# Routed output by blocks of tokens, silu at the start of the kernel, and the experts' spreads with 128 rows in rounded f32

## The chip, the cores and the metric

The kernel runs on the 8 cores of one Trainium2 chip. Four cores share one sequence of the batch and compute most of it four times over; each returns its own 256 of 1024 tokens. The metric is the device time in microseconds of the slowest core. On a core, TensorE (PE) multiplies, VectorE (DVE), ScalarE (ACT) and GpSimd (POOL) work on tiles, and SyncE (SP) issues most transfers.

## What is computed

Two transformer layers with a modulated LayerNorm in front of each part: a decayed 16-head attention, a routed attention and a routed MLP in the first layer, a selective scan and a routed expert sum in the second. The change touches the modulation, the output product of the routed attention, the residual behind it, and the weights of the last expert sum:

```python
mod = (_silu(L0_c) @ L0_wmod).reshape(L0_c.shape[0], 6, 1, -1)
h = _layernorm(x, axis=-1) * (1 + ca) + sa
...
attn_out = jnp.einsum('bth,ehc,bte->btc', attn, o_proj, rw)
hs = x + attn_out
n2 = _layernorm(hs, ln2_w, ln2_b)
...
moe_out = jnp.einsum('btei,eic,bte->btc', inter, w2, rw2)
return hs + moe_out
...
combined = jnp.einsum('te,eth->th', w, y)
```

There are 8 experts, 1024 tokens on a core, and 128 channels everywhere here; `rw` holds a weight for every token and expert.

## The kernel before

Activations lie with channels on the 128 partitions and tokens along the row (`m.xC`, `m.hC`, 1024 columns). The kernel is a row of blocks; in a block each engine runs its own list of instructions, held together by semaphores, and a barrier ends the block. Nothing of a later block starts before all engines have left the one before.

The first block (`load_and_constants`) issues four transfers on SP's queue: x, the weight tile `m.att` (1037 KB, with the modulation's weights and the two vectors `c` in it), a row of scalars, and the mixer's weights. The second block is the first LayerNorm. It turns x in eight pieces to tokens on partitions (L389), takes mean and variance on VectorE (L418, L421), the root on ScalarE (L466), its reciprocal and a shift on VectorE (L427, L430), normalises chunks 0 and 2 on VectorE (L436) and chunks 1 and 3 on ScalarE (L473), turns them back (L403), and puts them out with scale and bias (L480, L456). These are the modulation's: silu of `c` on ScalarE (L261), four small products on PE (L255), two steps on VectorE (L292, L293). They stand behind the second reciprocal in the lists of ScalarE and VectorE, so the puts wait for them.

The attention follows. Its Pool list ends with `gating_constants`, which makes selecting rows `m.sel_e` (24 rows of 8 x 128, in bf16) by a memset and three selects (L619). In the next block, `attention_output`, Pool clears and casts them into `m.sel_r` (L1266) and then takes the low parts of three weight tiles (L1244), while VectorE ends with two products per half of x (L1316: two SBUF inputs and a column) ahead of two LayerNorms.

`routed_output` goes through 16 steps, 8 experts for each half of the tokens. In a step PE spreads an expert's weights over 128 partitions (L1603, rounded f32), VectorE multiplies the attention's output by them (L1936), and PE adds the product with that expert's 128 columns of `op` into one bank (L1917, f32). VectorE adds each half to `m.hC` (L1929), and a LayerNorm follows. `routed_mlp` starts with the gate; PE computes the first eight hidden products (L105 to L107, three passes of rounded f32 each) into three banks that gelu on ScalarE empties (L2025), while VectorE works on the gate's weights. At the end the residual `m.hC` is added on VectorE.

In the last block, `expert_sums`, PE runs hidden products (L2615) and sums (L2622), both f32 with 256 columns, and one spread for an expert (L2627, 24 rows in bf16). Pool only scales the shared expert there.

## Time and profile before

| what | us |
|---|---|
| median of the 3 runs shown (lowest, highest) | 575.48 (565.62, 593.43) |
| the profiled execution | 565.7 |
| span of its slowest core, core 1 | 563.9 |
| spans of the other cores | 558.0 to 560.1 |
| busy on core 1: PE, DVE, ACT, POOL | 467.1, 418.8, 364.3, 249.3 |

Busy times are averages over stages that different engines bound. A stage is judged by what ends last in it: the wait in front of the last engine's instructions. All trace times below are microseconds from the span's start on core 1.

### The profile page before, as it was taken

To read this page: it belongs to the slowest core of one execution; us is meant where nothing else is said; L and a number is where in the kernel's file an instruction comes from. 1 tells how busy PE (TensorE), PEld (TensorE's weight loads), DVE (VectorE), ACT (ScalarE), POOL (GpSimd) and SP (SyncE) were. 2 spreads that over 40 slices of the span, in tenths; PEclk is the share of its full clock that TensorE was granted. 3 is DMA by queue.
4 is the path that set the end of the run, shared out by engine and by line. 5 is a ranking of instruction groups with operands and counts; after the bars stand their busy time and mean duration, and the time that the engine had idled before them with its cause. 6 is when DMAs were issued, how large, how long until landed. Compare 5 with 4: busy or idle time off the path is not lost. (4 is left out here: it accounts for less than half of the span.)

```text
span 563.9 us, 10120 instructions; the slowest of 8 cores (558.0 to 563.9 us)
## 1 busy us (share of the span) xinstructions
PE 467.1 (83%) x3452; PEld 287.9 (51%) x3452; DVE 418.8 (74%) x880; ACT 364.3 (65%) x649; POOL 249.3 (44%) x440
## 2 busy tenths in 40 slices
PE   3916998999999999876899899789879856547897
PEld 2601443434433443355688675558665645436675
DVE  4589987998999898267788646647789799994523
ACT  4571787888888888855632460467377499983642
POOL 4257888688678768460000000004203398970200
PEclk9965999999999999999999999989999787997999
DMA  5047834854330000000000000000090000000000
GB/s 146 15 104 202 257 93 116 249 191 134 105 87 1 3 2 2 2 1 1 1 1 0 1 1 2 0 1 0 2 342 1 0 2 0 0 3 0 1 0 10
DMA packets 9444, 29.29 MB, mean 52 GB/s; under 512 B 2480, under 2 KB 3376, under 8 KB 9008
## 3 DMA queue, kind: packets, MB, share of 16 engines
q1 hardware_dynamic: 7804, 26.33, 15.6%
q10 hardware_dynamic: 1204, 1.77, 1.1%
q0 software_dynamic: 384, 0.53, 0.4%
q8 instruction: 28, 0.46, 0.3%
q14 instruction: 24, 0.20, 0.1%
HBM read 23.38 MB, written 5.24 MB: 51 GB/s over the span
## 5 line engine op out<-in xcount | busy, mean ns | idle before, releaser
L1180 ACT ACTIVATE attention_arena<-bank 128x512 f32<-128x512 f32 x256 | 140.7, 596 | 37.5 <-PE bank L1032 29.0
L1161 DVE CUSTOM_DVE_ANT_0 attention_arena<-bank,attention_arena 128x1024 f32<-128x1024 f32 x128 | 149.6, 1221 | 6.4 <-PE bank L1019 5.9
L944 POOL TENSOR_TENSOR attention_arena<-attention_arena 128x256 f32<-128x256 f32 x128 | 76.7, 613 | 24.6 <-DVE attention_arena L1161 23.4
L1098 PE MATMUL bank<-attention_arena 128*32 128x256 f32 x1024 | 81.6, 391 | 0.4 <-ACT attention_arena L1180 0.2
L1976 POOL TENSOR_TENSOR scaled_low<-ffn_tile,scaled_high 128x512 fp32r<-128x512 f32 x8 | 10.4, 1296 | 141.5 <-ACT scaled_high L2038 141.5
L1019 PE MATMUL bank<-attention_arena 64*128 64x512 bf16 x256 | 51.3, 399 | 19.9 <-DMA attention_arena<-k_parts 14.0
L2491 POOL TENSOR_TENSOR mixer_arena<-mixer_arena 128x1536 f32<-128x1536 f32 x15 | 51.5, 3442 | 6.0 <-ACT mixer_arena L2419 6.0
L114 PE MATMUL bank<-ident 128*128 128x128 f32 x340 | 44.9, 284 | 0.1
L114 PEld LDWEIGHTS bank<-ident 128*128 128x128 f32 x340 | 42.9, 200 | 3.4 <-issue 2.4
L1068 PE MATMUL bank<-attention_arena 51*128 51x256 bf16 x384 | 37.7, 274 | 2.8 <-ACT attention_arena L1180 1.3
L1032 PE MATMUL bank<-ident,attention_arena 128*128 128x128 f32 x256 | 38.2, 283 | 0.0
L1098 PEld LDWEIGHTS bank<-attention_arena 128*32 128x32 f32 x1024 | 20.3, 108 | 34.6 <-ACT attention_arena L1180 23.2
L2433 ACT ACTIVATE bank<-mixer_arena 128x1024 f32<-128x1024 f32 x32 | 34.5, 1111 | 4.1 <-DVE mixer_arena L2473 4.1
L1032 PEld LDWEIGHTS bank<-ident,attention_arena 128*128 128x128 f32 x256 | 27.2, 141 | 15.8 <-ACT attention_arena L1180 12.4
L1068 PEld LDWEIGHTS bank<-attention_arena 51*128 51x128 bf16 x384 | 11.0, 94 | 44.1 <-ACT attention_arena L1180 32.5
L2375 PE MATMUL bank<-ident,mixer_arena 128*128 128x128 f32 x64 | 11.6, 310 | 25.7 <-DVE mixer_arena L2473 25.7
L2465 DVE CUSTOM_DVE_ANT_0 mixer_arena<-bank,mixer_arena 128x768 f32<-128x768 f32 x32 | 30.6, 958 | 2.3 <-ACT bank L2433 0.9
L1019 PEld LDWEIGHTS bank<-attention_arena 64*128 64x128 bf16 x256 | 12.5, 94 | 32.5 <-DMA attention_arena<-q_parts 12.4
L1603 PE MATMUL bank<-rounded_rwT,rounded_sel_e 128*128 128x512 f32 x48 | 23.7, 514 | 2.2 <-ACT rounded_rwT L1416 0.9
L2694 DVE TENSOR_TENSOR ex_tmp<-ex_tmp,bank 128x512 f32<-128x512 f32 x16 | 10.3, 684 | 18.2 <-PE bank L2627 17.7
L1121 DVE CAST attention_arena<-bank 3x512 bf16<-3x512 f32 x16 | 11.0, 689 | 17.0 <-PE bank L1042 17.0
L2659 ACT ACTIVATE ex_tmp<-bank,late 128x256 f32<-128x256 f32 x36 | 14.7, 474 | 13.4 <-PE bank L2615 13.3
(388 smaller groups left out, 1007.4 us busy)
## 6 DMA issues: line engine op xcount, KB each, us to landing
late<-exp_w SPq DMA_DIRECT2D x1, 4694.5 KB, 17.4
attention_arena<-q_parts SPq DMA_DIRECT2D x32, 96.0 KB
ffn_tile<-ffn_w SPq DMA_DIRECT2D x1, 3072.0 KB, 14.5
attention_arena<-before_folded SPq DMA_DIRECT2D x8, 144.0 KB
attention_arena<-k_parts SPq DMA_DIRECT2D x24, 48.0 KB
att_tile<-att_w SPq DMA_DIRECT2D x1, 1037.0 KB, 8.0
attention_arena<-q_parts SPq DMA_DIRECT2D x16, 64.0 KB
attention_arena<-q_folded SPq DMA_DIRECT2D x7, 144.0 KB
```

Source lines behind the costliest of these rows:

```text
L114: m.nc.tensor.matmul(out[:, 0:P], m.ident[:, :], m.ident[:, :], start=True, stop=True)
L944: nc.gpsimd.tensor_tensor(own(k), own(k), t.rowmax[:, k % 32:k % 32 + 1].broadcast_to([P, 2 * P]), ALU.subtract).then_inc(z.lowered, 1)
L1019: mm = nc.tensor.matmul(score[k % 2][:, h * SUP:(h + 1) * SUP], t.q[g % 2][rows, e, u % 2, i * P:(i + 1) * P], t.k[g % 2][rows, e, u % 2, ...
L1032: mm = nc.tensor.transpose(tile[:, (2 * q + i) * P:(2 * q + i + 1) * P], own(k)[:, s * P:(s + 1) * P], m.ident[:, :])
L1068: mm = nc.tensor.matmul(tiles[tile_of(b, e) % 3][:, q * 2 * P:(q + 1) * 2 * P], t.kf[g % 2][rows, q, keys:keys + P], t.qf[rows, g % 2, q, ...
L1098: mm = nc.tensor.matmul(pv[32 * h:32 * (h + 1), :], t.vstat[g % 2][:, j, h, :], t.probsT[:, b % PROBS, h // 2, h % 2, :], start=(s == 0), ...
L1161: nc.vector.tensor_tensor_reduce(weighted(k), score[k % 2][:, :], t.decay[:, start:start + T], 1.0, NEG, ALU.mult, ALU.max, t.rowmax[:, k ...
L1180: nc.scalar.activation(t.probsT[:, b % PROBS, e].rearrange("p q t -> p (q t)"), tiles[tile_of(b, e) % 3], ACT.Exp).then_inc(z.emptied, 1)
L1603: return m.nc.tensor.matmul(out, m.sel_r[:, e * P:(e + 1) * P], m.rwT_full[:, s * SUP:(s + 1) * SUP], start=True, stop=True)
L2433: nc.scalar.activation(dA[h][:, :], t.span[:, h, :], ACT.Exp, scale=t.A[:, h * DS + n:h * DS + n + 1]).then_inc(z.decayed, 1)
L2465: nc.vector.tensor_tensor_reduce(g, dA[h][:, 0:LEAD], g, 1.0, 0.0, ALU.mult, ALU.add, t.carry[:, at:at + 1]).then_inc(z.folded, 1)
L2491: ins = nc.gpsimd.tensor_tensor(t.g[:, n % GB, :, FEW:T], over_halves(t.Bs[:, n % BB, FEW:T]), t.u[:, :, FEW:T], ALU.mult)
```

## The change

Silu: the vectors `c` and the first two blocks of the modulation's weights move to the front of the weight tile and come with a transfer of their own (258 columns, 132 KB) on ScalarE's queue in the first block. ScalarE preloads silu's table there, computes silu ahead of the first root and then loads the root's table. VectorE takes the products behind the second statistics, ahead of the first reciprocal; PE waits for them ahead of the first back transpose.

Routed output: for each block of 128 tokens PE multiplies the attention's output with four experts' columns at once, twice, so tokens are on partitions and a routing weight is one number per partition. ScalarE scales the first four experts' tiles, VectorE scales the other four and adds them in, and two more additions fold four tiles to one (`m.sums`). `m.hC` is left as it is; the LayerNorm's raw transposes become two accumulating products with the identity (the residual and the sums), and `routed_mlp` adds the sums into its output bank by eight more products.

Selecting rows: they are no longer made in the attention's list, but in place, with 128 rows in f32, by `expert_rows`: in `attention_output` instead of the cast, and again in `expert_sums`, whose spreads and bias product now use 128 rows, the spread in rounded f32. Pool's first scaled tile is waited for by ScalarE ahead of the weights' copies.

The core of the diff (lines removed from `routed_output` are in the listing above):

```diff
@@ -63,9 +63,10 @@
 
 
 ATT_COLS, ATT_W = columns([
-    ("wq", D), ("wk", D), ("wv", D), ("wo", D), ("wmod0", 6 * D), ("wmod1", 6 * D), ("c", 2 * B),
+    ("c", 2 * B), ("wmod0", 6 * D), ("wq", D), ("wk", D), ("wv", D), ("wo", D), ("wmod1", 6 * D),
     ("bq", 1), ("bk", 1), ("bv", 1), ("bo", 1), ("ln1w", 1), ("ln1b", 1), ("ln2w", 1), ("ln2b", 1),
     ("smha_sim", E), ("moe_sim", E)])
+FIRST_COLS = 2 * B + 2 * D
 FFN_COLS, FFN_W = columns([
     ("qp", E * D), ("kp", E * D), ("vp", E * D), ("w1", E * D), ("w2", E * D), ("op", E * D)])
 FIRST_SPLIT, SECOND_SPLIT = ("qp", "kp", "vp"), ("w1", "w2")
...
@@ -212,9 +212,14 @@
         @block.sync
         def _(sp):
             sp.dma_start(m.xC[:, :], m.x_in).then_inc(m.x_loaded, 16)
-            sp.dma_start(m.att[:, :], m.att_in).then_inc(m.att_loaded, 16)
+            sp.dma_start(m.att[:, FIRST_COLS:ATT_W], m.att_in[:, FIRST_COLS:ATT_W]).then_inc(m.att_loaded, 16)
             sp.dma_start(m.row[:, :], m.row_in.partition_broadcast(P)).then_inc(m.att_loaded, 16)
             sp.dma_start(m.mix[:, :], m.mix_in).then_inc(m.mix_loaded, 16)
+
+        @block.scalar
+        def _(act):
+            act.dma_start(m.att[:, 0:FIRST_COLS], m.att_in[:, 0:FIRST_COLS]).then_inc(m.first_loaded, 16)
+            nc.scalar.preload_act_table(ACT.Silu)
 
         @block.gpsimd
         def _(pool):
@@ -257,8 +262,9 @@
         return mm
 
     def silu_on_scalar(self, act):
-        act.wait_ge(self.m.att_loaded, 32)
+        act.wait_ge(self.m.first_loaded, 16)
         self.m.nc.scalar.activation(self.silu_c, self.m.a("c"), ACT.Silu).then_inc(self.silu_ready, 1)
+        self.m.nc.scalar.preload_act_table(ACT.Sqrt)
 
     def ready_on_scalar(self, act):
         act.wait_ge(self.ready, 1)
...
         nc, m, ln, mod = self.m.nc, self.m, self.m.ln, self.mod
         for s in range(self.chunks):
             if ready is not None:
                 ready(pe, s)
             for j in range(self.blks):
                 at = s * self.width + j * P
-                mm = nc.tensor.transpose(self.raw(s)[:, j * P:(j + 1) * P], self.src[:, at:at + P], m.ident[:, :])
+                to = self.raw(s)[:, j * P:(j + 1) * P]
+                if turn is None:
+                    mm = nc.tensor.transpose(to, self.src[:, at:at + P], m.ident[:, :])
+                else:
+                    mm = turn(pe, s * self.blks + j, to)
             mm.then_inc(ln.raw_T, 1)
         if mod is not None:
             mod.first_on_tensor(pe)
         else:
...
@@ -439,6 +449,8 @@
 
         statistics(0)
         statistics(1)
+        if mod is not None:
+            mod.first_on_vector(dve)
         invert(1)
         invert(0)
         normalise(0)
@@ -450,7 +462,6 @@
             normalise(2)
             if mod is not None:
                 mod.squares_on_vector(dve)
-                mod.first_on_vector(dve)
             dve.wait_ge(ln.out_T, self.c_in + 3)
             for out in self.outs:
                 ins = nc.vector.tensor_scalar(out[:, self.cut(2)], self.back(2), self.scale, self.bias, ALU.mult, ALU.add)
@@ -480,6 +491,8 @@
                 ins = nc.scalar.activation(out[:, self.cut(s)], self.back(s), ACT.Identity, bias=self.bias, scale=self.scale)
             ins.then_inc(ln.put_act, 1)
 
+        if mod is not None:
+            mod.silu_on_scalar(act)
         root(0)
         root(1)
         normalise(1)
...
     step(nc.gpsimd.affine_select(out=m.causal[:, :], in_=m.causal[:, :], compare_op=ALU.is_ge, fill=NEG,
                                  base=0, pattern=[[-1, P]], channel_multiplier=1))
-    for part in range(NPART):
-        step(nc.gpsimd.affine_select(out=m.sel_e[:, :, :], in_=m.sel_e[:, :, :], compare_op=ALU.not_equal,
-                                     fill=1.0, base=-part * E, pattern=[[-1, E], [0, P]],
-                                     channel_multiplier=1))
     nc.gpsimd.iota(m.countdown[:, :], pattern=[[-1, E]], base=E, channel_multiplier=0,
                    allow_small_or_imprecise_dtypes=True)
     nc.gpsimd.memset(m.one_at_e[:, E:E + 1], 1.0)
     step(nc.gpsimd.tensor_copy(m.causal16[:, :], m.causal[:, :]))
+
+
+def expert_rows(m, pool):
+
+
+    nc, step = m.nc, m.pool.on(pool)
+    rows = m.sel_r[:, :].rearrange("p (e c) -> p e c", e=E)
+    step(nc.gpsimd.memset(m.sel_r.bitcast(F32)[:, :], 0.0))
+    for part in range(NPART):
+        step(nc.gpsimd.affine_select(out=rows, in_=rows, compare_op=ALU.not_equal, fill=1.0, base=-part * E,
+                                     pattern=[[-1, E], [0, P]], channel_multiplier=1))
 
 
 def spreading_rows(m, pool, first, count):
@@ -1260,10 +1278,8 @@
     with nc.Block() as block:
         @block.gpsimd
         def _(pool):
-            step = m.pool.on(pool)
             nc.gpsimd.memset(m.rwT_full.bitcast(F32)[:, :], 0.0)
-            step(nc.gpsimd.memset(m.sel_r.bitcast(F32)[:, :], 0.0))
-            nc.gpsimd.tensor_copy(m.sel_r[0:NPART * E, :], m.sel_e.rearrange("p e c -> p (e c)"))
+            expert_rows(m, pool)
             low_weights(m, pool, FIRST_SPLIT, z.w_high)
 
         @block.tensor
...
                 m.nC = n2
+                m.rw = turned[:, 3 * N:3 * N + NBLK * E].rearrange("p (k e) -> p k e", e=E)
+                m.sums = turned[:, 2 * N:3 * N].rearrange("p (k c) -> p k c", k=NBLK)
...
@@ -1889,54 +1909,66 @@
 def routed_output(m, tmp, norm):
 
 
+
     nc = m.nc
...
+    z = semaphores(m.sem, "ro_", ("product", "scaled", "taken", "folded"))
+    HALF = E // 2
+    Y = lambda k, i: m.bank[2 + k % 2][:, i * SUP:(i + 1) * SUP].rearrange("p (e c) -> p e c", e=HALF)
+    scaled = tmp[:, 0:2 * SUP].rearrange("p (u e c) -> p u e c", u=2, e=HALF)
+    taken = tmp[:, 2 * SUP:4 * SUP].rearrange("p (u e c) -> p u e c", u=2, e=HALF)
+    folded = tmp[:, 4 * SUP:4 * SUP + 4 * P].rearrange("p (u e c) -> p u e c", u=2, e=2)
+    assert HALF * D == SUP and D == P
     with nc.Block() as block:
         @block.tensor
         def _(pe):
...
+            def turn(pe, k, to):
+
+                pe.wait_ge(z.folded, 2 * (k + 1))
+                nc.tensor.matmul(to, m.hC[:, k * P:(k + 1) * P], m.ident[:, :], start=True, stop=False)
+                return nc.tensor.matmul(to, m.ident[:, :], m.sums[:, k, :], start=False, stop=True)
+
+            for k in range(NBLK):
+                for i in range(2):
+                    after(pe, (z.scaled, z.taken)[i], k - 1)
+                    nc.tensor.matmul(m.bank[2 + k % 2][:, i * SUP:(i + 1) * SUP], m.aC[:, k * P:(k + 1) * P],
+                                     ffn_columns(m, "op")[:, i * SUP:(i + 1) * SUP], start=True,
+                                     stop=True).then_inc(z.product, 1)
+            norm.on_tensor(pe, turn=turn)
 
         @block.scalar
         def _(act):
+            for k in range(NBLK):
+                act.wait_ge(z.product, 2 * k + 1)
+                after(act, z.taken, k - 1)
+                for e in range(HALF):
+                    ins = nc.scalar.activation(scaled[:, k % 2, e, :], Y(k, 0)[:, e, :], ACT.Copy, scale=m.rw[:, k, e:e + 1])
+                ins.then_inc(z.scaled, 1)
             norm.on_scalar(act)
 
         @block.vector
         def _(dve):
...
+            def fold(k):
+                dve.wait_ge(z.taken, k + 1)
+                nc.vector.tensor_tensor(folded[:, k % 2], taken[:, k % 2, 0:2, :], taken[:, k % 2, 2:4, :],
+                                        ALU.add).then_inc(z.folded, 1)
+
+            def finish(k):
+                dve.wait_ge(z.folded, 2 * k + 1)
+                nc.vector.tensor_tensor(m.sums[:, k, :], folded[:, k % 2, 0, :], folded[:, k % 2, 1, :],
+                                        ALU.add).then_inc(z.folded, 1)
+
+            for k in range(NBLK):
+                dve.wait_ge(z.product, 2 * k + 2)
+                dve.wait_ge(z.scaled, k + 1)
+                for e in range(HALF):
+                    ins = nc.vector.scalar_tensor_tensor(out=taken[:, k % 2, e, :], in0=Y(k, 1)[:, e, :],
+                                                         scalar=m.rw[:, k, HALF + e:HALF + e + 1],
+                                                         in1=scaled[:, k % 2, e, :], op0=ALU.mult, op1=ALU.add)
+                ins.then_inc(z.taken, 1)
+                if k:
+                    finish(k - 1)
+                fold(k)
+            finish(NBLK - 1)
             norm.on_vector(dve)
 
 
+                s, j = divmod(k, BLKS)
+                nc.tensor.matmul(acc(s)[:, j * P:(j + 1) * P], m.sums[:, k, :], m.ident[:, :], start=(j == 0), stop=False,
+                                 skip_group_check=True)
             pe.wait_ge(z.n_low, 1)
             for c in range(UPS_FIRST):
                 hidden(c)
...
+        m.rwTf_full, m.rwT_full, m.sel_r = tile("rwTf", OWN), tile("rwTr", OWN, F32R), tile("ex_sel", E * P, F32R)
+        m.rwTf, m.rwT = m.rwTf_full[0:NPART * E, :], m.rwT_full[0:NPART * E, :]
         norm = LayerNorm(m, m.x_own, m.hC, m.scale1(1, 4, 0), m.shift(1, 3, 0), tmp=0, tokens=OWN, arena=tile("ex_norm", 512))
...
-                nc.tensor.matmul(wB[e % 2], m.sel_e[:, e, :], m.rwT[:, 0:OWN], start=True, stop=True).then_inc(z.spread, 1)
+                nc.tensor.matmul(wB[e % 2], m.sel_r[:, e * P:(e + 1) * P], m.rwT_full[:, :], start=True,
+                                 stop=True).then_inc(z.spread, 1)
 
             norm.on_tensor(pe)
             for chunk in range(norm.chunks):
...
             spread_own(1)
-            nc.tensor.matmul(acc, m.l("bd")[0:NPART * E, :], m.rwTf[:, :], start=False, stop=False)
+            nc.tensor.matmul(acc, m.l("bd"), m.rwTf_full[:, :], start=False, stop=False)
...
+            act.wait_ge(z.shared_scaled, 1)
             gating.finish_on_scalar(act)
...
         @block.gpsimd
         def _(pool):
+            nc.gpsimd.memset(m.rwT_full.bitcast(F32)[:, :], 0.0)
+            nc.gpsimd.memset(m.rwTf_full[:, :], 0.0)
+            expert_rows(m, pool)
             pool.wait_ge(m.exp_loaded, 16)
-            nc.gpsimd.tensor_scalar(sbd, m.l("sbd"), SHARED, None, ALU.mult).then_inc(z.sbd, 1)
+            nc.gpsimd.tensor_scalar(sbd, m.l("sbd"), SHARED, None, ALU.mult)
             for c in range(PER_E):
                 pool.wait_ge(z.gelu, c + 1)
                 nc.gpsimd.tensor_scalar(scaled[:, c % XB, :], gelu[:, c % GELUS, :], SHARED, None,
```

## Rows read from the trace of the kernel before

**Rows 1.** Busy time by stage: stretch, us, engines' busy (instructions), PEclk, DMA share, GB/s.
```profile
338.60:357.50 18.90, 18.34 (x52) 9.44 (x52) 11.91 (x18) 1.28 (x1) 0.00 (x0) 1.00 0.01 1
```

**Rows 2.** Timeline, first LayerNorm: start us, us, engine, line, operation, count [idle before].
```profile
4.44 1.97 PE L389 MATMUL bank<-ident,xC 128*128 128x128 f32 x8 [4.44 <-DMA xC<-x_channels]
...
6.96 0.17 DVE L427 RECIPROCAL small<-small 128x2 f32<-128x2 f32 x1 [0.36 <-ACT small L466]
...
9.86 1.28 ACT L261 ACT_TABLE_LOAD   x1
...
10.07 0.16 DVE L430 SCALAR_TENSOR_TENSOR small<-attention_arena,small 128x2 f32<-128x2 f32 x1
...
11.41 1.01 PE L255 MATMUL bank<-small,att_tile 128*128 128x1 f32 x4 [5.01 <-ACT small L261]
...
12.65 0.17 DVE L293 TENSOR_SCALAR gsign<-mod 128x2 f32<-128x2 f32 x1
...
13.52 0.80 ACT L473 ACTIVATE attention_arena<-bank,small 128x128 f32<-128x128 f32 x2
```

**Rows 3.** Transfers: queue, count, KB each, median us from issue to landing.
```profile
att_tile<-att_w SPq DMA_DIRECT2D x1, 1037.0 KB, 8.0
...
xC<-x_channels SPq DMA_DIRECT2D x1, 512.0 KB, 3.7
```

**Rows 4.** Timeline, end of the attention and attention output, Pool and VectorE.
```profile
228.62 3.53 POOL L619 TENSOR_SCALAR_AFFINE_SELECT sel_e<-sel_e 24x1024 bf16<-24x1024 bf16 x3
...
229.98 0.98 DVE L307 TENSOR_SCALAR gsign<-mod 128x10 f32<-128x10 f32 x1
...
241.91 1.03 POOL L1266 CAST rounded_sel_e<-sel_e 24x1024 fp32r<-24x1024 bf16 x1
...
247.53 2.33 POOL L1244 TENSOR_TENSOR vp_low<-ffn_tile,vp_high 128x1024 fp32r<-128x1024 f32 x1
...
247.98 2.43 DVE L1316 SCALAR_TENSOR_TENSOR xC<-ffn_qkv,gate,xC 128x512 f32<-128x512 f32 x1
...
251.11 0.75 DVE L1316 SCALAR_TENSOR_TENSOR xC<-ffn_qkv,gate,xC 128x512 f32<-128x512 f32 x1 [0.70 <-ACT ffn_qkv L1334]
```

**Rows 5.** Timeline, routed output, TensorE.
```profile
349.17 0.79 PE L1603 MATMUL bank<-rounded_rwT,rounded_sel_e 128*128 128x512 f32 x1
...
350.25 0.79 PE L1603 MATMUL bank<-rounded_rwT,rounded_sel_e 128*128 128x512 f32 x1
...
354.14 2.74 PE L1917 MATMUL bank<-ffn_tile 128*128 128x512 f32 x6
```

**Rows 6.** VectorE's prices: groups by line and shape (busy us, mean ns), and a timeline row.
```profile
L436 DVE TENSOR_SCALAR raw<-bank,raw,small 128x128 f32<-128x128 f32 x12 | 4.4, 405 | 0.2
...
L1311 DVE TENSOR_TENSOR ffn_qkv<-bank,ffn_qkv 128x128 f32<-128x128 f32 x8 | 2.3, 292 | 0.3
...
L456 DVE TENSOR_SCALAR ffn_h<-bank,gsign,mod 128x256 f32<-128x256 f32 x1 | 0.5, 544 | 0.5 <-PE bank L403 0.5
...
254.05 0.73 DVE L436 TENSOR_SCALAR raw<-bank,raw,small 128x128 f32<-128x128 f32 x2
```

**Rows 7.** MLP: a timeline row of TensorE, and stretches as in rows 1.
```profile
373.45 0.50 PE L105 MATMUL bank<-n_low,w_high 128*128 128x512 f32 x1 [1.88 <-ACT gelu L2025]
...
374.40:375.40 1.00, 1.00 (x4) 0.81 (x3) 0.86 (x5) 0.60 (x1) 0.00 (x0) 0.50 0.09 16
...
376.40:377.40 1.00, 1.00 (x4) 0.75 (x3) 0.10 (x1) 0.32 (x2) 0.00 (x0) 0.50 0.00 0
```

**Rows 8.** Last block: two timeline rows, then the chain that ended last.
```profile
517.99 0.23 POOL L2679 TENSOR_SCALAR small<-late 128x1 f32<-128x1 f32 x1 [12.79 <-POOLq L2359]
...
519.95 0.16 DVE L430 SCALAR_TENSOR_TENSOR small<-ex_norm,small 128x1 f32<-128x1 f32 x1
...
538.33 0.21 PE bank L2627
...
542.19 0.21 PE bank L2627
```

More of the change, by code:

```diff
@@ L395, in on_tensor @@
         for s in range(self.chunks):
-            if mod is not None and s == self.chunks - 1:
+            if mod is not None and s == 0:
                 pe.wait_ge(mod.ready, 1)
@@ L1479, in __init__ @@
         self.rest, self.top_tmp = take(KE), take(6 * KE)
+        if kept is not None:
+            self.rw = kept
     def start_on_scalar(self, act):
@@ L2575, in expert_sums @@
     nc = m.nc
-    names = ("up", "gelu", "spread", "shared_scaled", "scaled", "used", "biased", "added", "stored", "sbd")
+    names = ("up", "gelu", "spread", "shared_scaled", "scaled", "used", "biased", "added", "stored")
     z = semaphores(m.sem, "ex_", names)
```

69 lines of the change are left out of this document (15 added, 54 removed).

## The prediction, made before the change was run

> **What bounds the kernel now.** I read the busy times by stage first, then the timeline of each place that the diff touches, then the list of lines by shape for prices, and last the chain of waits for the end. The stages follow one another through barriers, so each edit is worth what it does to the end of its own stage. In the routed output PE is busy 18.34 of 18.90 us [rows 1]: this stage is bound by TensorE. In the first LayerNorm ScalarE is the late one: it loads a table at 9.86 and only then does silu, and its last normalisation starts at 13.52 though the shift that it needs was made at 10.07 + 0.16 = 10.23 [rows 2]. The expert stage is paced by PE, 542.19 - 538.33 = 3.86 us for one expert [rows 8]. The attention in between is not touched; what comes before it moves it as a whole.
>
> **The change part by part.** All against the profiled execution: 565.7 us, of which 563.9 are the span of its slowest core. The runs shown have a median of 575.48, 9.8 us higher.
>
> *Silu first.* The table load (1.28) and silu leave the middle of the LayerNorm; the products of the modulation move behind the eight raw transposes, and VectorE takes them ahead of the first reciprocal. PE ends the transposes at 4.44 + 1.97 = 6.41; the small transfer now shares the DMA engines with x, which I price at 0.3 (below). From the start of the products to the end of the last vector step on them takes 12.65 + 0.17 - 11.41 = 1.41 [rows 2]. So the first reciprocal starts near 6.41 + 0.3 + 1.41 + 0.1 = 8.2 instead of 6.96: everything on VectorE is 1.25 later. The last shift is then there at 10.23 + 1.25 = 11.5, ScalarE is free after one put by about 11.8, and starts the last normalisation at 11.8 instead of 13.52. Less a little for PE I take **-1.6**. The small transfer has 132 KB; x, four times as large, lands 3.7 us after its issue, and the whole weight tile after 8.0 [rows 3]. If the small one lands with x, silu at 4.4 and the reload of the root's table (1.28) end at 5.9, and the first variance is not kept waiting. Its share of x's time is at most 3.7 x 132/512 = 1.0. The best case, no delay and no wait for the products on VectorE, is -2.9; the worst is the landing time of the large tile, worked out below as +1.8.
>
> *Rows made in place (attention output).* Pool's selecting rows leave the end of the attention, where they end at 232.15, long before the block behind the barrier, whose cast starts at 241.91 [rows 4]: nothing. They come back ahead of the three low parts of the weights: three selects of 1024 columns, 3.53 for three, for one cast of 1.03 [rows 4]. Pool's last low part thus ends 2.5 later, near 252.4. Behind it is VectorE: its product with two SBUF inputs (L1316) took 2.43 in its first call, until 250.41, half a microsecond past Pool's end (247.53 + 2.33 = 249.86), and 0.75 in its second, with Pool idle [rows 4]. That reads as a wait for Pool's instruction. With the new order the second product, starting at 251.11 before, meets the last low part and ends near 253.5 instead of 251.86, and the statistics stand behind it on VectorE: **+1.7**. Bounds: 0, if the instructions happen to interleave, and 2.5, the whole shift. The Trainium skill (SBUF — State Buffer, Who interferes with whom) says that a VectorE instruction with two SBUF inputs and a GpSimd instruction that reads SBUF exclude each other for a whole instruction; the trace agrees with 2.43 us, and it speaks against this part of the change.
>
> *Routed output.* Before, each of 16 steps is a spread and two passes of 0.43 ((2.74 - 0.59)/5), pitch 350.25 - 349.17 = 1.08, together 17.4 [rows 5]. After, 16 products of 512 columns in two passes, without spreads: 16 x 0.86 = 13.8, 1.72 for a block of tokens. Beside it ScalarE scales four tiles, 1.6 at the price of two of the normalisation, 0.80 [rows 2], and not more than PE's 1.72. VectorE does four scaled additions and two additions for a block. An addition of 128 columns is 0.292 alone, one with two pointers 0.405; I take 0.35 for one pointer. Two neighbours of 0.405 are done in 0.73, so they overlap by 0.08 [rows 6]. A block is then 4 x 0.27 + 0.21 + 0.35 (256 columns: 0.14 more, as between 128 and 256 in those rows) = 1.64, under PE's 1.72. First scaled block: 338.6 + 0.86 + 0.16 + 1.5 = 341.1; the last of eight starts 7 x 1.72 later, at 353.2; four additions and the three folding steps behind add 2.1: statistics from 355.3 instead of 357.5, -2.2. I take **-1.8** for semaphores between dependent steps. The other bound is no overlap at all and the dearest row: 4 x 0.405 + 0.29 + 0.43 = 2.34 a block, 341.1 + 18.7 + 0.3 = 360.1, or +2.6. The raw transposes become two products of two passes each; the first six blocks are turned while VectorE still folds, the last two cost some 4 x 0.11 each behind the fold, under the statistics of the first pair. ScalarE's table load, at the start of the stage before, follows its last scaling, under VectorE's last steps.
>
> *The sums in the MLP.* Eight products of 128 columns, two passes each, go on PE between the gate and the first hidden products: a pass of 512 columns takes 0.43 [rows 5], so one of 128 some 0.11, and 16 of them 1.8 us. Before, PE was idle for 1.88 us there, waiting for gelu [rows 7], so they are hidden; uncovered they would cost 1.8 less what gelu's table load still covers, at most 0.3. Right behind this idle stretch the granted clock is 0.50, the lower of its two levels (1.2 GHz), in three cuts of 1 us [rows 7]. With the gap filled PE goes on without idling, and I expect the higher level: half of three microseconds is 1.5, of which I take **-1.4**. Bounds: -1.5, and +0.3 if the clock falls all the same.
>
> *The experts' spreads.* A cycle of 3.86 holds 16 passes of 256 columns at 0.215, 3.44: the bf16 spread of 24 rows takes 0.42 [rows 5, 8]. A rounded spread of 512 columns took 1.08 - 0.86 = 0.22 in the routed output [rows 5]; one of 256 columns is no dearer: 0.21 saved for each of six, **-1.3**; the first two and the bias product stay out. Bounds: 0, and -2.5 if a spread cost nothing. Ahead of them Pool now makes the rows: three memsets (1536 columns, 1.6 us at a select's rate) and three selects of about 1.1 each, from Pool's start at 517.99 [rows 8] on, so the selects from about 519.6. The shift on VectorE (L430, two SBUF inputs) started at 519.95 [rows 8], within the first select, and would wait until about 520.8: **+0.85** on the chain to the gate. That a select blocks VectorE shows in the trace: a step on 10 columns takes 0.98 during the selects and ends with the second of three [rows 4]. Bounds: 0, and +2.6 if selects of 128 partitions in f32 cost as much as a low part, 2.33 [rows 4].
>
> Sum: -1.6 + 1.7 - 1.8 - 1.4 - 1.3 + 0.85 = -3.55; 565.7 - 3.5 = **562.2 us**. Each part is under 0.4% of the time, and they have both signs.
>
> **The rivals.**
> 1. *VectorE becomes the bound of the routed output.* For it: six vector instructions for a block of 128 tokens, where before 16 steps of one instruction served all eight; against it: the overlap in [rows 6]. The rest of the sum is -1.75, so it decides from +1.75 on, which is (357.5 + 1.75 - 341.4)/8 = 2.23 us a block. At 2.34: 565.7 - 1.75 + 2.6 = 566.6, slower than before.
> 2. *The clock falls all the same.* If TensorE's clock goes down from the gaps ahead of the MLP and not from this one, -1.4 becomes 0: 563.6. For it: the gate waits on ScalarE in front remain. Against it: the 0.50 follows straight on the 1.88 us.
> 3. *The small transfer is late.* If it lands with the large tile, 8.0 after an issue behind that of x, at about 9.2, silu and the reload of the table end at 10.7 and the first reciprocal starts near 11.7, 4.75 late instead of 1.25; the stage ends 3.5 later than forecast, +1.9: 562.2 + 3.5 = 565.7, no change. Against it: x lands 3.7 us after issue on the same engines.
> 4. *VectorE doesn't wait for Pool.* +1.7 and +0.85 vanish: 559.6. Against it: 2.43 in [rows 4].
>
> **How the numbers follow.** Chances: the forecast 0.50, rival 1 0.17, rival 2 0.18, rival 3 0.07, rival 4 0.08. The single execution lies between 559 and 567.5 by these cases. A set of runs can have its median above its best run: here 9.8 us, which on 562.2 gives 572. The range therefore goes from 558 to 573; the likeliest case alone has 560 to 565. A measurement of this kernel tells 2% (11.5 us) from no change. No case reaches it; 0.03 on either side is for costs that no row shows, and for runs whose clock differs by more than the change.
>
> **What would show it.** In the profile after: silu before 5.5 us and the last put of the first LayerNorm near 14.1; the second product of L1316's kind ending near 253.5 less 1.6; a routed output of about 16.7 us from its first product to the first statistics, with VectorE under 1.8 a block; PEclk 1.00 where it was 0.50 in the MLP; a cycle of about 3.65 per expert and a shift that waits for a select. I am wrong if the routed output is not shorter, if the MLP's clock still falls, or if the stages in between, where nothing is edited, move by more than the sum.

## The result and the profile after

The changed kernel takes 565.32 us (median of 20 runs, 560.72 to 581.22) against 569.69 us for the kernel before (20 runs): the ratio is 0.9939, with a 95% interval of 0.991 to 0.9968, or 3.5 us less. This ratio and all below are of the fast runs alone, without those in which the cores of a die ran longer at a lower clock, so they are not the quotients of the medians beside them. Timed once more on another occasion it was 0.9895 (0.9859 to 0.9931), 564.34 against 569.57 us. Both are under the 2% that I called a difference, and both are a gain.

The table gives stage lengths in us, taken from the traces of all eight cores. A stage runs from the first work named to the next (the routed output from the end of the last instruction ahead of it); "again" is a second profile of the same kernel (the last two experiments). The start is a mean over the cores, since it differs from core to core, and so is the attention; the rest are medians, and repeat to 0.05.

| stage | before | before again | changed | changed again |
|---|---|---|---|---|
| x landed, mean of cores | 4.88 | 4.85 | 6.36 | 6.40 |
| head projections start, mean | 16.47 | 16.45 | 15.64 | 15.64 |
| attention, first scores to end, mean | 197.7 | 200.5 | 200.5 | 200.7 |
| attention output to first statistics | 11.74 | 11.74 | 13.49 | 13.48 |
| routed output to first statistics | 19.17 | 19.17 | 16.60 | 16.60 |
| MLP, gate to copied weights | 13.17 | 13.17 | 11.58 | 11.57 |
| experts, transposes to copied weights | 12.33 | 12.33 | 12.92 | 12.95 |
| from there to the end | 33.57 | 33.57 | 31.49 | 31.48 (cores 4 to 7) |

In the last column the last row is that of four cores: on the other four the granted clock was 0.81 from there on, and the stretch took 37.5.

The edited stages add up to -0.8 + 1.75 - 2.57 - 1.6 + 0.6 - 2.1 = -4.7 us on a core whose clock had fallen in the MLP, -3.1 on one where it had not. The measured -3.5 lies between them; I had forecast -3.55. The attention, which nothing edits, is 2.8 us longer than in the profile that I read, and as long as in a second one of the same kernel.

The timeline of the changed kernel's first LayerNorm, on its slowest core (compare [rows 2]):

```profile
7.86 1.97 PE L397 MATMUL bank<-ident,xC 128*128 128x128 f32 x8 [7.86 <-DMA xC<-x_channels]
8.03 0.20 ACT L266 ACTIVATE small<-att_tile 128x2 f32<-128x2 f32 x1 [5.56 <-DMA att_tile<-att_w]
8.26 1.28 ACT L267 ACT_TABLE_LOAD   x1
...
11.03 0.17 DVE L437 RECIPROCAL small<-small 128x2 f32<-128x2 f32 x1
...
16.35 0.56 ACT L491 ACTIVATE attention_arena<-bank,mod,gsign 128x256 f32<-128x256 f32 x1 [0.75 <-PE bank L413]
```

x lands at 7.86, where it landed at 4.44 on the slowest core before, and the small transfer at 8.03. From x's landing on the stage is 9.2 to 9.4 us instead of 11.6; but on four of eight cores (0, 2, 5 and 6, one of each pair) x comes at 7.5 to 7.9, and there the head projections start between 0.2 earlier and 1.3 later than before.

The attention output, GpSimd and VectorE (compare [rows 4]):

```profile
244.29 3.56 POOL L642 TENSOR_SCALAR_AFFINE_SELECT rounded_sel_e<-rounded_sel_e 128x1024 fp32r<-128x1024 f32 x3
...
250.28 2.86 DVE L1332 SCALAR_TENSOR_TENSOR xC<-ffn_qkv,gate,xC 128x512 f32<-128x512 f32 x1
...
252.55 2.79 POOL L1262 TENSOR_TENSOR vp_low<-ffn_tile,vp_high 128x1024 fp32r<-128x1024 f32 x1
...
253.41 2.48 DVE L1332 SCALAR_TENSOR_TENSOR xC<-ffn_qkv,gate,xC 128x512 f32<-128x512 f32 x1 [0.27 <-ACT ffn_qkv L1350]
...
255.81 0.48 DVE L428 BATCH_NORM_STATS2 raw<-bank 128x6 f32<-128x128 f32 x2
```

The second product takes 2.48 instead of 0.75: it runs beside the last low part, as forecast, and the statistics stand behind it.

The routed output (compare [rows 5]), TensorE, VectorE and ScalarE:

```profile
342.65 13.97 PE L1933 MATMUL bank<-ffn_tile,ffn_a 128*128 128x512 f32 x32 [0.62 <-PEq L1810]
...
343.78 1.14 ACT L1944 ACTIVATE ffn_tile<-bank,raw 128x128 f32<-128x128 f32 x4 [1.44 <-PE bank L1933]
...
346.75 1.13 DVE L1964 SCALAR_TENSOR_TENSOR ffn_tile<-bank,raw,ffn_tile 128x128 f32<-128x128 f32 x4
347.79 0.28 DVE L1957 TENSOR_TENSOR raw<-ffn_tile 128x128 f32<-128x128 f32 x1
347.99 0.42 DVE L1952 TENSOR_TENSOR ffn_tile<-ffn_tile 128x256 f32<-128x256 f32 x1
348.46 1.12 DVE L1964 SCALAR_TENSOR_TENSOR ffn_tile<-bank,raw,ffn_tile 128x128 f32<-128x128 f32 x4
```

A block is 348.46 - 346.75 = 1.71 us on VectorE, as much as TensorE needs (13.97/8 = 1.75, its last end included): the two engines are even.

The MLP in stretches as in [rows 7], and the last block (compare [rows 8]):

```profile
370.00:372.00 2.00, 1.96 (x18) 1.70 (x18) 0.89 (x5) 1.43 (x3) 0.00 (x0) 1.00 0.03 8
372.00:374.00 2.00, 2.00 (x14) 1.72 (x13) 1.76 (x10) 1.57 (x3) 0.00 (x0) 1.00 0.00 0
374.00:376.00 2.00, 1.94 (x9) 1.28 (x8) 1.73 (x9) 1.92 (x5) 0.00 (x0) 1.00 0.00 0
376.00:378.00 2.00, 2.00 (x11) 1.65 (x10) 1.66 (x8) 1.75 (x4) 0.00 (x0) 1.00 0.00 0
```

```profile
517.70 3.56 POOL L642 TENSOR_SCALAR_AFFINE_SELECT ex_sel<-ex_sel 128x1024 fp32r<-128x1024 f32 x3
...
518.11 0.70 DVE L440 SCALAR_TENSOR_TENSOR small<-ex_norm,small 128x1 f32<-128x1 f32 x1
...
539.95 0.47 PE L2663 MATMUL bank<-rwTr,ex_sel 128*128 128x256 f32 x1
...
543.53 0.47 PE L2663 MATMUL bank<-rwTr,ex_sel 128*128 128x256 f32 x1
```

TensorE is busy throughout, and its clock stays at its higher level (1.00, 2.4 GHz) through the products that ran at 0.50 before (8.5 to 11 us behind the gate's start, here 376 to 378); the shift waits for a select (0.70 instead of 0.16); an expert's cycle is 543.53 - 539.95 = 3.58 instead of 3.86.

What the profile shows against all this is the attention, where the second group of heads waits for its keys. The row is TensorE's on core 5 of the changed kernel; the stretches have the columns of [rows 1], of that core and then of the kernel before's core 1:

```profile
92.08 0.39 PE L1037 MATMUL bank<-attention_arena 64*128 64x512 bf16 x2 [2.76 <-DMA attention_arena<-k_parts]
```

```profile
88.00:92.00 4.00, 1.24 (x16) 0.27 (x12) 1.69 (x4) 2.27 (x5) 3.56 (x14) 1.00 0.28 79
92.00:96.00 4.00, 3.92 (x31) 2.06 (x32) 2.42 (x4) 1.26 (x3) 3.00 (x7) 0.67 0.56 136
```

```profile
88.00:92.00 4.00, 2.12 (x28) 0.60 (x24) 2.03 (x5) 2.46 (x5) 3.56 (x13) 1.00 0.31 75
92.00:96.00 4.00, 4.00 (x48) 2.13 (x40) 3.10 (x6) 2.71 (x5) 3.68 (x10) 1.00 0.59 143
```

TensorE idles 2.76 us here, and behind it the clock is 0.67 at the mean of four microseconds, as it falls to its lower level (0.50) within them. In the changed kernel this happens on five cores, with idle times of 2.1 to 2.9 us; in the first profile of the kernel before no clock falls here, and no wait is over 1.8 us.

### The profile page after: what moved, and what is told of

Read it like the earlier page. It is cut to its first block and busy times, and to the rows that moved or that the text cites. A ratio compares the mean times of both kernels' runs of the same rounds, so it can differ in the third digit from the quotient of the medians.

```text
span 560.6 us, 10243 instructions; the slowest of 8 cores (555.5 to 560.6 us)
## 1 busy us (share of the span) xinstructions
PE 463.7 (83%) x3476; PEld 289.0 (52%) x3476; DVE 421.1 (75%) x910; ACT 373.5 (67%) x681; POOL 252.9 (45%) x444
## 3 DMA queue, kind: packets, MB, share of 16 engines
q1 hardware_dynamic: 7804, 26.20, 15.2%
## 5 line engine op out<-in xcount | busy, mean ns | idle before, releaser
L1050 PE MATMUL bank<-ident,attention_arena 128*128 128x128 f32 x256 | 39.9, 292 | 0.0
L1050 PEld LDWEIGHTS bank<-ident,attention_arena 128*128 128x128 f32 x256 | 28.7, 146 | 16.3 <-ACT attention_arena L1198 12.3
L653 POOL TENSOR_SCALAR_AFFINE_SELECT sel_n<-sel_n 96x256 bf16<-96x256 bf16 x48 | 19.3, 403 | 7.4 <-POOL sel_n L653 0.5
L2696 ACT ACTIVATE ex_tmp<-bank,late 128x256 f32<-128x256 f32 x36 | 14.7, 473 | 11.6 <-PE bank L2651 11.5
## 6 DMA issues: line engine op xcount, KB each, us to landing
late<-exp_w SPq DMA_DIRECT2D x1, 4694.5 KB, 16.8
```

The lines of the kernel that those rows point to most:

```text
L653: step(nc.gpsimd.affine_select(out=rows, in_=rows, compare_op=ALU.not_equal, fill=1.0, base=-part * 2 * DS - first, pattern=[[-1, count], ...
L1050: mm = nc.tensor.transpose(tile[:, (2 * q + i) * P:(2 * q + i + 1) * P], own(k)[:, s * P:(s + 1) * P], m.ident[:, :])
```

## Experiments

**Start undone.** Is the attention longer because it starts earlier?

```diff
-            sp.dma_start(m.att[:, FIRST_COLS:ATT_W], m.att_in[:, FIRST_COLS:ATT_W]).then_inc(m.att_loaded, 16)
-            act.dma_start(m.att[:, 0:FIRST_COLS], m.att_in[:, 0:FIRST_COLS]).then_inc(m.first_loaded, 16)
+            sp.dma_start(m.att[:, :], m.att_in[:, :]).then_inc(m.att_loaded, 16)
```

(silu, its table load and the two vector steps back in their old places.)

> The changed kernel with its first part taken back: one weight transfer behind x, silu and its table load in the middle of the first LayerNorm, as in the kernel before; all other parts stay. Theory A (what the start gains is given back in the attention: its second group's keys land no earlier, so TensorE stands longer at them, and its clock falls): x lands at about 4.9 us on all cores, the first LayerNorm takes 11.6 again instead of 9.2 to 9.4, and the attention from its first scores to its end takes about 197.7 as before instead of 201.4 at the median, with idle times of TensorE ahead of the second group of at most 1.8 us and no lower clock behind them. The later stages stay as in the changed kernel, so spans are about 0 to 1.5 us shorter than its. Theory B (the attention is longer because something else of the change moved, such as the place of a tile in SBUF when the bf16 rows were taken out): the attention stays near 201 although the start is the old one, and spans are about 1 us longer than the changed kernel's.

The first LayerNorm is 11.60 again, x lands at 5.06 (mean), the head projections start at 16.66 instead of 15.64. The attention stays at 201.0 with waits of 1.3 to 3.9 us on seven cores and none on the eighth. Theory A falls: the start is not the cause. Whether anything else of the change is, this run leaves open. The ratio, 0.9959 (0.9856 to 1.0062), tells nothing apart.

**Small transfer behind x.**

```diff
             sp.dma_start(m.xC[:, :], m.x_in).then_inc(m.x_loaded, 16)
+            sp.dma_start(m.att[:, 0:FIRST_COLS], m.att_in[:, 0:FIRST_COLS]).then_inc(m.first_loaded, 16)
...
-            act.dma_start(m.att[:, 0:FIRST_COLS], m.att_in[:, 0:FIRST_COLS]).then_inc(m.first_loaded, 16)
```

> The changed kernel with the small transfer of 129 KB issued on SyncE's queue right behind x and ahead of the rest of the weights, and not on ScalarE's queue at the same time as x. Theory A (the two transfers share the engines and the memory, and one core of each pair loses by it): x lands at 4.3 to 5.5 us on all cores, as before, instead of 7.5 to 7.9 on four of them; silu comes about 1 us behind x, and the first LayerNorm takes 9.3 to 10.3, so that the head projections start at 14.3 to 15.3 on all cores instead of 14.1 to 17.2. Theory B (x is late for another reason, such as which core of a pair starts first): x still lands at 7.5 us and more on some cores. By the theory on the second group's keys the attention takes back most of the earlier start: 200 to 203 us on all cores, the whole within 1.5 us of the changed kernel.

On core 5 of this kernel:

```profile
5.03 1.97 PE L397 MATMUL bank<-ident,xC 128*128 128x128 f32 x8 [5.03 <-DMA xC<-x_channels]
...
7.61 0.20 ACT L266 ACTIVATE small<-att_tile 128x2 f32<-128x2 f32 x1 [5.60 <-DMA att_tile<-att_w]
```

x lands at 4.3 to 5.4 on all cores, the LayerNorm takes 9.4 to 10.9, and the head projections start at 15.00 (mean): theory A. The small transfer beside x was what made x late. Now it lands behind x itself, so silu comes up to 2.6 us behind x, where I had expected about 1; the start is 0.6 earlier at the mean than in the changed kernel. The Trainium skill (DMA: Bandwidth & Descriptors, Issuing engines are not separate DMA queues) says that transfers issued by different engines run on the same 16 DMA engines and interleave; x's 7.86 beside 5.03 agrees. The ratio is 0.9919 (0.986 to 0.9977).

**Products in the wait for the second group's keys.**

```diff
+                        if g == 1 and e == 1:
+                            after(pe, z.weighted, k - 1)
+                            keep_running(m, score[k % 2], 8)
                         pe.wait_ge(m.plain_loaded[e], PLAIN_QUERIES + PLAIN * g)
```

> The changed kernel with eight products of the identity (sixteen passes of 128 columns, about 2 us) on TensorE ahead of the wait for the second group's second half of queries and keys in the attention. Nothing lands earlier. Theory A (the clock falls because of the idle time there): the idle time is 0 to 1 us instead of 1.0 to 2.9, the granted clock of the 10 us behind it stays 1.00 where it went to 0.50 for some 6 us, and the attention takes 197 to 199.5 instead of 198.4 to 202.4, 2 to 3 us less on the five cores that idled over 2 us. Theory B (the whole length is only the wait for the keys, the clock beside it costs nothing): the attention stays at 201 or gets longer by the part of the products that a short wait doesn't cover, up to 1 us.

```profile
88.00:92.00 4.00, 2.65 (x26) 2.08 (x26) 0.60 (x2) 1.23 (x3) 3.70 (x14) 1.00 0.33 75
92.00:96.00 4.00, 4.00 (x46) 1.94 (x45) 3.03 (x5) 2.70 (x5) 2.31 (x5) 1.00 0.56 144
```

These are stretches of core 5. The clock stays at 1.00 behind the wait on seven of eight cores, so its fall there follows on the idle time; on the eighth, core 7, 2.1 us of idling were left, and it fell. The attention's mean is 200.4 all the same: the odd cores, which wait longest, take 201.4 instead of 202.1, the even ones 199.4 instead of 198.8, as the products outlast their wait. I had expected 2 to 3 us on the late cores. The ratio is 0.9899 (0.9829 to 0.9969).

**Rows made once, at the end of the attention, and copied.** (A memset and three selects on `m.sel_e`, in bf16 with 128 rows, go back into `gating_constants`.)

```diff
...
 def expert_rows(m, pool):
-    step(nc.gpsimd.memset(m.sel_r.bitcast(F32)[:, :], 0.0))
-    for part in range(NPART):
-        step(nc.gpsimd.affine_select(out=rows, in_=rows, compare_op=ALU.not_equal, fill=1.0, base=-part * E,
-                                     pattern=[[-1, E], [0, P]], channel_multiplier=1))
+    m.nc.gpsimd.tensor_copy(m.sel_r[:, :], m.sel_e.rearrange("p e c -> p (e c)"))
```

> The changed kernel with the experts' selecting rows made once, of 128 partitions in bf16, at the end of the attention where GpSimd is idle, and copied into the rounded f32 tile where the changed kernel makes them in place: one copy of about 1.0 us instead of a memset and three selects (4.5 us), in the attention output and in the experts' sums. Theory A (VectorE's instructions with two SBUF inputs wait behind GpSimd's selects and its late low parts): from the first product of the attention output to the first statistics 11.74 us as before instead of 13.49, and from the experts' first transposes to the copied weights 12.3 instead of 12.93; sum -2.35 us. Theory B (these stages are longer for another reason): 13.5 and 12.9 stay.

Timeline rows of core 6, attention output and last block:

```profile
242.63 1.04 POOL L644 CAST rounded_sel_e<-sel_e 128x1024 fp32r<-128x1024 bf16 x1
...
248.27 2.34 POOL L1263 TENSOR_TENSOR vp_low<-ffn_tile,vp_high 128x1024 fp32r<-128x1024 f32 x1
...
252.84 0.75 DVE L1333 SCALAR_TENSOR_TENSOR xC<-ffn_qkv,gate,xC 128x512 f32<-128x512 f32 x1 [1.68 <-ACT ffn_qkv L1351]
...
517.34 0.16 DVE L441 SCALAR_TENSOR_TENSOR small<-ex_norm,small 128x1 f32<-128x1 f32 x1
```

The stages are 11.74 and 12.38: theory A. The loss of 1.75 us in the one and 0.54 of the 0.59 in the other go with GpSimd's selects, and VectorE's instructions are back at 0.75 and 0.16: both losses were waits of VectorE for GpSimd. The ratio is 0.9886 (0.9808 to 0.9963).

**The kernel before with the gap in the MLP filled.**

```diff
             gating.start_on_tensor(pe)
+            keep_running(m, acc(0), 8)
             pe.wait_ge(z.n_low, 1)
```

> The kernel before with one addition: eight products of the identity (sixteen passes of 128 columns) on TensorE in the MLP, at the place where the changed kernel makes its sums; their result is not used. Theory A on the MLP (the clock falls because TensorE idles 1.88 us ahead of the hidden products): from the first gate product to the copied weights 11.6 us on all cores, where the kernel before had 13.17 on five of eight. Rival (the clock falls for what lies ahead of the MLP): 13.2 stays on about five. All stages ahead of the MLP are those of the kernel before, so this is also a second look at its attention: if the 201 us of the changed kernel, which stayed when its start was taken back, come from the change, the attention here takes 196.7 to 199.4 as in the first profile of the kernel before; if they come from the occasion of the run, it takes 198 to 203.

The MLP's stretch is 11.57 to 11.61 on all eight cores. The attention, which is that of the kernel before, has a mean of 200.4 and waits of 0.9 to 3.6 us. So its length is not due to the change. Nor is it fixed on one occasion: in the series of runs to which this one belongs, 28 of 29 executions of the kernel before have spans of 558.5 to 564.2 us (means of their cores), and the first profile has 559.5. The whole, 0.9991 (0.9957 to 1.0025), doesn't show the 1.6 us of this one stage.

**Queries of the second group issued by GpSimd.**

```diff
-                    load_queries(m, sp, t, g, e, m.plain_loaded)
+                    if (g, e) != (1, 1): load_queries(m, sp, t, g, e, m.plain_loaded)
...
+                    load_queries(m, pool, t, 1, 1, m.first_keys_loaded)
...
```

> The changed kernel with the six transfers of the second group's second half of queries issued by GpSimd instead of SyncE, so that the six of its keys behind them start about 4 us earlier on SyncE's queue (each of its issues takes 0.65 us). Theory A (TensorE stands 1 to 4 us at these keys because they are issued too late, and its clock falls behind it where it stands over 2 us): the idle time ahead of the second group is under 0.3 us on all cores, the clock of the 10 us behind it is 1.00, and the attention takes 196 to 199 us instead of 198 to 203, 2.5 to 4 us less at the median. Rival (the transfers are limited by the engines and the memory, not by the issues): the keys land no more than 1 us earlier and the attention stays over 199.5 at the median; or GpSimd is held by its six issues (3.5 us) and VectorE behind it.

GpSimd and then TensorE, core 1:

```profile
77.39 3.47 POOL L788 DMA_DIRECT2D attention_arena<-q_parts  x6 [0.26 <-issue]
80.85 2.69 POOL L1007 MEMSET attention_arena<- 128x3072 f32 x1
83.45 0.98 POOL L1008 MEMSET attention_arena<- 128x1024 f32 x1
...
90.06 1.27 POOL L996 COPY attention_arena<-attention_arena 3x512 bf16<-3x512 bf16 x2
```

```profile
91.38 0.39 PE L1092 MATMUL bank<-attention_arena 51*128 51x256 bf16 x4 [3.91 <-POOL attention_arena L996]
```

No core waits for keys any more; all eight wait 3.9 us for GpSimd instead, which its six issues (3.47) and the waits ahead of them have made late, and the clock falls behind it as before. The attention takes 203.0 (mean), and the ratio is 1.0001 (0.9966 to 1.0036). The wait for keys went, and another of the same size or more came in its place; that earlier keys shorten the attention is not shown.

**Three alterations at once** (small transfer behind x, rows copied, queries on GpSimd).

> The changed kernel with three alterations at once: the small transfer on SyncE's queue right behind x, the selecting rows made once at the end of the attention and copied, and the second group's second half of queries issued by GpSimd. If the readings of the single runs hold: x lands at 4.3 to 5.5 us on all cores, the attention takes 196 to 199, the attention output 11.74 and the experts' gate 12.4. Against the changed kernel that is 0.7 + 2.5 + 2.3 = 5.5 us less, about 559 to 560 us in a disturbance-free run, 1.8 to 2.2% under the kernel before. If the queries on GpSimd bring nothing, about 562.

The start (14.51), 11.74 and 12.38 came as expected, the attention (202.8) did not: 0.9949 (0.9919 to 0.9979).

**Three alterations, with the products instead of the queries on GpSimd** (the diffs of the second, third and fourth experiment together).

> The changed kernel with three alterations: the small transfer on SyncE's queue right behind x, the selecting rows made once at the end of the attention in bf16 and copied, and eight products of the identity ahead of the wait for the second group's second half of queries and keys; the queries stay on SyncE's queue. By the single runs: x lands at 4.0 to 5.5 us on all cores (0.6 us less at the mean of the starts), the attention output takes 11.74 and the experts' gate 12.4 (2.3 us less), and the attention 198 to 202.5 with TensorE's clock at 1.00 behind the second group's wait on nearly all cores (0 to 1 us less). Together 3 to 4 us less than the changed kernel: the ratio to the kernel before at 0.985 to 0.990. If the readings of single stages don't add up over the slowest core, 0.992 to 0.995 as for the changed kernel.

The ratio is 0.9901 (0.9875 to 0.9927), 563.87 against 569.91 us. The head projections start at 14.91 (mean), the attention takes 200.3, the clock behind the wait is 1.00 on all cores, and the last block starts at 511.24 (mean) instead of 513.48 and 514.27 in the two profiles of the changed kernel. I had expected 0.985 to 0.990. In the time this can't be told from the changed kernel's 0.9939 and 0.9895.

**Spreads of 24 rows in rounded f32, and of 128 rows in bf16.**

```diff
-                nc.tensor.matmul(wB[e % 2], m.sel_r[:, e * P:(e + 1) * P], m.rwT_full[:, :], start=True,
+                nc.tensor.matmul(wB[e % 2], m.sel_r[0:NPART * E, e * P:(e + 1) * P], m.rwT, start=True,
```

```diff
...
-        m.rwTf_full, m.rwT_full, m.sel_r = tile("rwTf", OWN), tile("rwTr", OWN, F32R), tile("ex_sel", E * P, F32R)
+        m.rwTf_full, m.rwT_full, m.sel_r = tile("rwTf", OWN), tile("rwTr", OWN, BF16), tile("ex_sel", E * P, BF16)
...
```

> The changed kernel with the experts' spreads over the first 24 rows alone, in rounded f32 still (the other 104 rows are zero, so the result is the same). Theory A (a product of 24 rows between products of 128 is what made the bf16 spread dear): the cycle of one expert is 3.8 to 3.9 us as before, instead of 3.58. Theory B (the change of type between bf16 and f32 is what made it dear): the cycle stays 3.55 to 3.6, and the stretch from the copied weights to the end 31.5.

> The changed kernel with the experts' spreads over 128 rows, but in bf16 as before. Theory A (24 rows are dear): the cycle of one expert is 3.55 to 3.6 us, the stretch from the copied weights to the end 31.5. Theory B (the change of type is dear): 3.8 to 3.9 and 33.5. If each has a share, both runs lie between.

TensorE of the first, then of the second, core 1:

```profile
542.19 0.38 PE L2663 MATMUL bank<-rwTr,ex_sel 24*128 24x256 f32 x1
...
546.15 0.38 PE L2663 MATMUL bank<-rwTr,ex_sel 24*128 24x256 f32 x1
```

```profile
539.75 0.27 PE L2663 MATMUL bank<-rwTr,ex_sel 128*128 128x256 bf16 x1
...
543.32 0.27 PE L2663 MATMUL bank<-rwTr,ex_sel 128*128 128x256 bf16 x1
```

Cycles of 3.96 and 3.57 us, and 34.2 and 31.4 to the end: theory A. With 128 rows a cycle is 3.58 in rounded f32 and 3.57 in bf16, with 24 rows 3.96 and (in the kernel before) 3.86: the 24 rows made the spread dear, and the type counts for 0.10 at most. The Trainium skill (TensorEngine Tiling (Array Packing), Tiling Modes, Key Properties) says that changing the tiling mode drains TensorE, and lists modes of 32 and of 128 rows; 0.38 us more for a product with a fifth of the rows, between products of 128, agrees with that, though no run here shows the draining itself.

**The sums left out of the MLP.**

```diff
-            for k in range(NBLK):
-                s, j = divmod(k, BLKS)
-                nc.tensor.matmul(acc(s)[:, j * P:(j + 1) * P], m.sums[:, k, :], m.ident[:, :], start=(j == 0), stop=False,
-                                 skip_group_check=True)
...
```

(The first product into each output bank then starts it anew.)

> The changed kernel without the eight products that add the residual stream's sums in the MLP (the routed output's experts' part is left out of the stream there), so TensorE idles some 1.9 us again ahead of the hidden products, as in the kernel before. Theory A (the idle time lowers the clock): from the first gate product to the copied weights 13.2 us on about half of the cores or more, 11.6 on the others, where runs with the place filled had 11.6 on 52 of 56 cores. Rival (the clock falls for what lies ahead, and the five cores of the first profile were chance): 11.6 on all or all but one.

The idle 1.88 us is back, and with it 13.17 to 13.21 on seven of eight cores. Core 7, TensorE's row and two stretches:

```profile
376.82 0.50 PE L106 MATMUL bank<-n_low,w_high 128*128 128x512 f32 x1 [1.88 <-ACT gelu L2056]
```

```profile
376.00:378.00 2.00, 1.18 (x4) 1.00 (x5) 1.73 (x9) 1.87 (x5) 0.00 (x0) 0.90 0.00 0
378.00:380.00 2.00, 2.00 (x6) 1.56 (x5) 1.62 (x8) 1.05 (x2) 0.00 (x0) 0.50 0.00 0
```

Over all profiles with the place empty it was longer on 18 of 24 cores (5, 7 and 6 of eight), with the place filled on 4 of 96. So the idle time is what the lower clock follows on here, though not each time.

**Both kernels once more.**

> The changed kernel once more, as it is, to see how far its stages repeat. The edited stages should repeat to 0.1 us: first LayerNorm 9.2 to 9.4, attention output 13.49, routed output 16.60, MLP to the copied weights 11.6, experts' gate 12.92, from there to the end 31.5. The attention, where nothing is edited, should lie anywhere from 197 to 203 by core, its median between 199.5 and 201.5. Time against the kernel before: a ratio of 0.990 to 0.997, as in the first comparison; if the kernel with the three alterations gained something of its own, this is above its 0.9901.

> The kernel before once more, as it is. If the length of the attention in its first profile (median 197.7, no core over 199.4) was one of that occasion, it is 199.5 to 201.5 at the median here, as it was in the kernel before with the gap filled (200.3), with idle times of over 2 us at the second group's keys on some cores and a lower clock behind them. If it is a property of the kernel before, it is 196.7 to 199.4 on all cores again. In the MLP about half of the cores or more should have 13.17 from the first gate product to the copied weights, the rest 11.57.

The edited stages repeat (table above). The attention of the kernel before is now 198.0 to 203.3, mean 200.5. One row and two stretches of it, core 3:

```profile
92.09 0.39 PE L1019 MATMUL bank<-attention_arena 64*128 64x512 bf16 x2 [3.68 <-DMA attention_arena<-k_parts]
```

```profile
88.00:92.00 4.00, 0.39 (x4) 0.11 (x4) 0.78 (x2) 1.41 (x3) 3.66 (x14) 1.00 0.34 84
92.00:96.00 4.00, 3.91 (x28) 1.39 (x29) 2.47 (x4) 1.09 (x2) 1.33 (x4) 0.57 0.52 141
```

The kernel before has the long wait and the lower clock too. The profile on which I built the prediction was a favourable one in the attention, by 2.8 us; in the profiles of four later occasions, on four chips, its mean was 200.1 to 201.0 wherever the queries stayed on SyncE. There the stretch of stores and loads from the first store to the first load of the second group took 48.1 us (mean of cores); it is 49.8 in this second profile, and 49.7 and 49.5 in those of the changed kernel. Why it was shorter that time stays open.

## Why the prediction was right or wrong

*The base failed, and the sum came near partly by luck.* "All against the profiled execution: 565.7 us" set the forecast against one execution, which is 4.0 us under the median of the kernel before (569.69). In a second profile (567.25 us) the attention is 2.8 longer at the mean of the cores and the time 1.55 longer; how much of the 4.0 is the attention's stays open. In the other series the kernel before has medians from 565.90 to 572.48. I saw the distance to the runs' median and put it into the upper end of the range, not into the predicted time. -3.55 on 569.69 gives 566.1, and 565.32 was measured; the 562.2 is 3.1 too low. The range, 558 to 573, holds it. The terms missed in both directions, by 1.2 us (silu, and the MLP at the mean of the cores) and by 1.8 (routed output, spreads, select), and these largely cancel in the sum.

*That a measurement tells only 2% from no change: failed.* The prediction says so, and that no case reaches it. 20 runs of each kernel gave 0.991 to 0.9968, so they told a gain of 0.6% from none.

*Silu first: the mechanism held, the transfer was mis-sized.* Forecast -1.6 with 0.3 for the shared DMA engines, a price that the prediction doesn't work out; measured -0.8 at the mean of the cores. The stage from x's landing on gained 2.3, more than the 1.9 that the sum implies: counted from there, the first reciprocal came 0.5 to 0.65 later, where the sum has 0.95. But x came 1.5 later at the mean, and 2.1 to 3.6 later on one core of each pair. My bound for its share, 1.0, was too narrow as well. This isn't rival 3: on every core the small transfer landed within 0.3 us of x, as forecast, and not with the large tile. It was x that came late, which no rival named.

*Rows in the attention output: right.* +1.7 forecast, +1.75 measured, by the wait named, and it went when the selects went.

*Routed output: right in kind, too small.* -1.8 taken, -2.57 measured, beyond my bound of -2.2. ScalarE's four tiles took 1.14, not the 1.5 to 1.6 worked out from two of 0.80, and the 0.4 for semaphores doesn't show. VectorE's block of 1.64 was 1.71 beside TensorE's 1.72, so rival 1 was nearer than it looks: nothing is left between the engines.

*The sums in the MLP: right where the clock had fallen.* -1.4 forecast, -1.6 measured there. It had fallen on five cores, core 1 of my rows among them, and not on all, so at the mean the gain is 1.0. Rival 2 shows on 4 of 96 cores.

*The experts: mis-sized.* The spreads gave -2.1 instead of -1.3: 0.28 a cycle instead of 0.21, 1.7 for six, and by difference about 0.4 for the first two and the bias product, which I had left out and which also had 24 rows. I took a 512-column spread's 0.22 for one of 256 columns; it took 3.58 - 3.44 = 0.14. Why the old spread cost more, its 24 rows, the prediction didn't ask. The wait for the select cost 0.6 instead of 0.85. Rival 4 is refuted by both waits.

## What to carry to other kernels

Read stages in more than one profile before a forecast of less than 1% is set against a single execution: here a stage that nothing edits differed by 2.8 us between two profiles of one kernel, while the medians of the edited stages repeated to 0.05. A transfer moved to an idle queue can hold up one that is needed first (here x by 1.5 us); try it behind that one. Where GpSimd's work moves into a stage in which VectorE reads two SBUF tiles, count the wait (here 1.75 us), or make the data in a stage where neither waits for it and copy it.

## What was unexpected

A product over 24 rows between products over 128 costs 0.38 us more in rounded f32 than one over all 128, zero rows included (3.96 against 3.58 us a cycle), and 0.29 more in bf16 (3.86 against 3.57). Over 128 rows the type makes no difference.

The odd core of a pair is the slow one in the attention, in both kernels and all pairs but one of the four profiles' sixteen: 202.1 against 198.9 us (means in the second profile of the kernel before). Its 24 loads of the second group take longer to issue, 15.7 to 16.8 against 15.2 us there, and in most pairs it waits longer for them. What makes the odd core slower was not tried.
